# A two-layer perceiver block on eight cores: the order of the last stage is planned anew, the gelu table is loaded as a step of its own, and the norms take powers of two columns

**Profile.** The page is one execution under the profiler, slowest core; times in us unless marked ns, Lnnn a source line. Parts: engine busy times, 40 slices in busy tenths (PEclk is TensorE's granted clock), DMA queues, the critical chain, the costliest instruction groups (busy, mean ns, idle before and its releaser), DMA issues. The chain is left out here.

```text
span 244.1 us, 3894 instructions; the slowest of 8 cores (241.9 to 244.1 us)
## 1 busy us (share of the span) xinstructions
PE 185.3 (76%) x1370; PEld 143.1 (59%) x1372; DVE 136.3 (56%) x400; ACT 119.8 (49%) x313; POOL 40.9 (17%) x94
## 2 busy tenths in 40 slices
PE   7652637585715399798789998784869999989994
PEld 7330413343303299797324446463659999989993
DVE  1455577878533616953557667748464365555422
ACT  2331485949422322223267866720766553586550
POOL 2404040201121099500300002014000010100000
PEclk9985575557555559999999999996559999999999
DMA  6999999500000000000000000000000000000000
GB/s 139 261 343 322 334 345 344 189 0 0 0 1 0 0 0 4 0 3 0 0 0 4 3 0 3 0 3 1 0 0 3 0 0 4 0 23 3 0 3 21
DMA packets 2921, 14.37 MB, mean 59 GB/s; under 512 B 324, under 2 KB 1622, under 8 KB 2134
## 3 DMA queue, kind: packets, MB, share of 16 engines
q1 hardware_dynamic: 2342, 13.26, 16.5%
q10 hardware_dynamic: 560, 0.87, 1.7%
HBM read 13.86 MB, written 0.26 MB: 58 GB/s over the span
## 5 line engine op out<-in xcount | busy, mean ns | idle before, releaser
L1594 ACT ACTIVATE d_h<-d_bk,c_w 128x256 f32<-128x256 f32 x64 | 25.1, 474 | 18.3 <-PE d_bk L1488 18.3
L1504 PE MATMUL d_bk<-c_w,d_h 128*128 128x128 f32 x256 | 31.1, 275 | 0.0
L1504 PEld LDWEIGHTS d_bk<-c_w,d_h 128*128 128x128 f32 x256 | 30.0, 192 | 0.1
L1486 PE MATMUL d_bk<-d_fT_hi,c_w_hi 128*128 128x256 f32 x64 | 20.7, 323 | 0.9 <-DVE d_fT_lo L1710 0.9
L1528 ACT ACTIVATE d_prob<-d_bk,d_negtop 128x128 f32<-128x128 f32 x64 | 18.0, 381 | 4.2 <-DVE d_negtop L1657 2.2
L1487 PE MATMUL d_bk<-d_fT_lo,c_w_hi 128*128 128x256 f32 x64 | 18.5, 289 | 0.0
L1488 PE MATMUL d_bk<-d_fT_hi,c_w_lo 128*128 128x256 f32 x64 | 18.4, 288 | 0.0
L1749 DVE SCALAR_TENSOR_TENSOR c_x<-d_bk,d_comb,c_x 128x128 f32<-128x128 f32 x32 | 9.8, 347 | 13.4 <-PE d_bk L1504 13.3
L1657 DVE TENSOR_REDUCE d_negtop<-d_bk 128x4 f32<-128x512 f32 x16 | 10.6, 686 | 7.8 <-PE d_bk L1357 7.8
L596 PE MATMUL b_y<-b_h,c_w 128*128 128x256 f32 x12 | 7.2, 702 | 9.5 <-DVE b_h L731 9.5
L1486 PEld LDWEIGHTS d_bk<-d_fT_hi,c_w_hi 128*128 128x128 f32 x64 | 12.7, 198 | 1.8 <-DVE d_fT_lo L1710 1.1
(11 more groups left out here) (278 smaller groups left out, 425.1 us busy)
## 6 DMA issues: line engine op xcount, KB each, us to landing
c_w<-ffn_w SPq DMA_DIRECT2D x2, 2048.0 KB, 21.2
c_gate<-ffn_gate SPq DMA_DIRECT2D x1, 2048.0 KB, 29.2
c_up<-ffn_up SPq DMA_DIRECT2D x1, 2048.0 KB, 33.8
c_down<-ffn_down SPq DMA_DIRECT2D x1, 2048.0 KB, 38.8
c_w<-pack SPq DMA_DIRECT2D x1, 1224.0 KB, 13.8
c_w<-pack ACTq DMA_DIRECT2D x1, 594.0 KB, 11.1
...
```

The costliest lines, as they stand in the source:

```text
L1486: nc.tensor.matmul(bank, chip.w1_hi[:, e, inner], fT_hi[:, i % 2, :], start=True, stop=False)
L1504: last = nc.tensor.matmul(answer_bank(i, t), h[:, i % 2, m, t * P:(t + 1) * P], chip.w2[:, e * M + m, :], start=(m == 0), stop=(m == M - 1))
L1594: nc.scalar.activation(h[:, i % 2, m, :], pair(bank_h[m // 2])[:, m % 2, :], ACT.Gelu, bias=chip.weight("b1")[:, e * M + m:e * M + m + 1]) ...
```

**Timings so far.**

| | us |
|---|---|
| median of 3 runs | 248.24 |
| the 3 runs | 245.6, 248.24, 253.89 |
| the profiled execution | 245.84 |
| its span on the slowest core (4) | 244.1 |
| spans of the 8 cores | 241.9 to 244.1 |
| busy on core 4: TensorE, VectorE, ScalarE, GpSimd | 185.3, 136.3, 119.8, 40.9 |

**Task.**

```python
x = x + xattn(ctx, ctx, layernorm(x), mask, ...)   # "d": 16 heads of 8, 128 keys, softmax
x = x + ssm(layernorm(x), ...)                      # "e": inside, x is normed once more
x = x + moe(layernorm(x), ...)                      # "f": top 2 of 8 experts, all 8 computed
# e, inside:
x_ln = layernorm(x) * g + b;  xp, gate = split(x_ln @ W_in.T + b_in)
xc = silu(conv4(xp));  u = (xc @ W_c.T + b_c) * sigmoid(xc @ W_d.T + b_d)
y = scan(u)            # h = decay * h + u
out = (y * sigmoid(gate)) @ W_out.T + b_out + x
# f, inside, for each of the 8 experts e:
h = gelu(layernorm(x)_e @ w1[e] + b1[e]) @ w2[e] + b2[e];  out += combine[:, e] * h
```

**Modification.** It changes three things, all in the back.

1. The order. The bonus by half is replaced by a table `PRIORITY` of 104 numbers, one for a kind of task and half, which are added to the rank. Planned lengths are changed as well, and `plan` is written faster with the same rule.
2. The table of gelu is a task `table` of ScalarE that needs only the last `prob`.
3. The norms. VectorE adds the epsilon behind the statistics; GpSimd takes a power of 2 columns at once in all three blocks. The factor `(1 + eps) ** -0.5` is moved into the scale of the copy that follows (`e_xT`, `f_xT`). What the residual needs is a task `e_shift` behind `e_rstd`.

```diff
-DRAIN = {"PE": 0.22, "ACT": 0.08, "DVE": 0.08, "POOL": 0.12}
+DRAIN = {"PE": 0.18, "ACT": 0.07, "DVE": 0.07, "POOL": 0.1}
...
     def norm(st, u, *needs):
-        add(st + "stats", u, "DVE", 0.95, *needs)
-        add(st + "rstd", u, "POOL", 1.0, (st + "stats", u))
-        add(st + "norm", u, "DVE", 0.7, (st + "rstd", u))
+        add(st + "stats", u, "DVE", 1.0, *needs)
+        add(st + "rstd", u, "POOL", 0.72, (st + "stats", u))
+        add(st + "norm", u, "DVE", 0.57, (st + "rstd", u))
...
+    add("table", 0, "ACT", 1.28, ("prob", UNITS - 1))
...
-        add("e_keep", u, "DVE", 0.7, ("e_norm", u))
+        add("e_shift", u, "POOL", 1.2, ("e_rstd", u))
+        add("e_keep", u, "DVE", 0.57, ("e_norm", u), ("e_shift", u))
...
-    first = lambda n: 12.0 if half_of(n) == 0 and n[0] not in EXPERTS else 0.0
-    return plan(tasks, first)
+    return tasks
+PRIORITY = {
+    "attend1": -2.4, "b20": -6.2, "b21": -23.3, "b2_add0": -22.3, "b2_add1": 8.1, "best0": 1.1, "best1": 14.7,
...
+def back_plan():
+    return plan(back_order(), lambda name: PRIORITY.get(name[0] + str(half_of(name)), 0.0))
...
             for what, k, *rest in ORDER:
                 u = k
-                if what == "gelu" and table != "gelu":
+                if what == "table":
                     act.preload_act_table_set("gelu_and_others")
...
                     pool.wait_ge(mv_ready[st][u], 1)
-                    nc.gpsimd.tensor_scalar(ve2[:, 0, w], var, 1.0 + LN_EPS, LN_EPS * LN_EPS, ALU.mult, ALU.add)
-                    steps.done(nc.gpsimd.tensor_scalar(ve2[:, 1, w], var, 1.0, LN_EPS, ALU.mult, ALU.add))
-                    nc.gpsimd.tensor_tensor(rstd2[:, :, w], ve2[:, :, w], neghalf2[:, :, w], ALU.pow).then_inc(rstd_ready[st][u], 1)
...
+                    nc.gpsimd.tensor_tensor(twice[:, w], chip.ve[:, w], chip.neghalf[:, w], ALU.pow).then_inc(rstd_ready[st][u], 1)
+                elif what == "e_shift":
+                    steps.done(nc.gpsimd.tensor_scalar(chip.rstd[:, w], var, 1.0, LN_EPS, ALU.mult, ALU.add))
+                    steps.done(nc.gpsimd.tensor_tensor(chip.rstd[:, w], chip.rstd[:, w], chip.neghalf[:, w], ALU.pow))
+                    nc.gpsimd.tensor_scalar(keep_x[:, 0, w], chip.rstd[:, w], 1.0, 1.0, ALU.mult, ALU.add)
+                    nc.gpsimd.tensor_tensor(keep_x[:, 1, w], chip.rstd[:, w], chip.mv[:, w, 0], ALU.mult).then_inc(shift_ready[u], 1)
...
                 if what[2:] == "stats":
-                    row_stats(chip, steps, chip.x, chip.stats, chip.mv, u, mv_ready[st][u])
+                    row_stats(chip, steps, chip.x, chip.stats, chip.mv, u, aggr_ready[st][u])
+                    dve.wait_ge(aggr_ready[st][u], 1)
+                    w = slice(TPH * u, TPH * u + TPH)
+                    nc.vector.tensor_scalar(chip.ve[:, w], chip.mv[:, w, 1], LN_EPS if st == "d_" else TWICE_EPS, None,
+                                            ALU.add).then_inc(mv_ready[st][u], 1)
```

More of the change, by code:

```diff
@@ L1077, in plan @@
         way_of(name)
-    rank = {name: way[name] + bonus(name) for name in tasks}
-    seen, free, order, gaps = {}, {}, [], {}
-    waiting = list(tasks)
-    while waiting:
-        starts = {}
-        for name in waiting:
-            engine, _, needs, frees = tasks[name]
-            if all(other in seen for other in needs + frees):
-                starts[name] = max([free.get(engine, 0.0)] + [seen[other] for other in needs + frees])
-        soonest = min(starts.values())
-        name = max((n for n in starts if starts[n] <= soonest + slack), key=lambda n: rank[n])
+    rank = {name: way[name] + prior(name) for name in tasks}
+    left = {name: len(needs) + len(frees) for name, (_, _, needs, frees) in tasks.items()}
+    ready = {name: 0.0 for name in tasks if left[name] == 0}
+    seen, free, order, gaps = {}, dict.fromkeys(DRAIN, 0.0), [], {}
+    while ready:
+        starts = {name: max(free[tasks[name][0]], at) for name, at in ready.items()}
+        soonest = min(starts.values()) + slack
+        name = max((n for n in starts if starts[n] <= soonest), key=lambda n: rank[n])
         engine, length, _, frees = tasks[name]
-        gaps[name] = starts[name] - max([free.get(engine, 0.0)] + [seen[other] for other in frees])
+        gaps[name] = starts[name] - max([free[engine]] + [seen[other] for other in frees])
         free[engine] = starts[name] + length
@@ L1093, in plan @@
         order.append(name)
-        waiting.remove(name)
+        del ready[name]
+        for other in after[name]:
+            left[other] -= 1
+            if left[other] == 0:
+                ready[other] = max(seen[n] for n in tasks[other][2] + tasks[other][3])
+    assert len(order) == len(tasks)
     return order, gaps, max(seen.values())
@@ L1165, in back_order @@
             add("taps", u, "ACT", 0.9, ("project", u, c), prior("taps"), e=c)
-            add("convolve", u, "DVE", 1.55, ("taps", u, c), prior("convolve"), e=c)
+            add("convolve", u, "DVE", 1.46, ("taps", u, c), prior("convolve"), e=c)
             add("x_tanh", u, "ACT", 0.41, ("convolve", u, c), prior("x_tanh"), e=c)
@@ L1177, in back_order @@
             add("d_plus", u, "POOL", 0.4, ("d_tanh", u, f), prior("d_plus"), e=f)
-            add("scan", u, "DVE", 1.75, ("d_plus", u, f), ("drive_c", u, 1), ("gate_tanh", u), prior("scan"), e=f)
+            add("scan", u, "DVE", 1.7, ("d_plus", u, f), ("drive_c", u, 1), ("gate_tanh", u), prior("scan"), e=f)
         add("e_bias", u, "PE", 0.43, frees=(("d_tanh", u, 1),))
@@ L1187, in back_order @@
         add("logits", u, "PE", 0.4, ("f_xT", u))
-        add("best", u, "DVE", 2.2, ("logits", u))
+        add("best", u, "DVE", 1.95, ("logits", u))
         add("weight_tanh", u, "ACT", 0.25, ("best", u))
@@ L1201, in back_order @@
             add("up", u, "PE", 1.42, ("x_lo", u, e), earlier("up", 1), e=e, frees=(earlier("gelu", 1), ("prob", UNITS - 1)))
-            add("gelu", u, "ACT", 1.75, ("up", u, e), earlier("down", 2), e=e)
+            add("gelu", u, "ACT", 1.6, ("up", u, e), earlier("down", 2), ("table", 0), e=e)
             add("down", u, "PE", 1.8, ("gelu", u, e), e=e, frees=(earlier("answers", 2), ("e_xT", HALVES - 1) if i == LAST else None))
             add("answers", u, "DVE", 0.65, ("down", u, e), ("weights", u), earlier("answers", 1) if e else ("b2_add", u), e=e)
-    first = lambda n: 12.0 if half_of(n) == 0 and n[0] not in EXPERTS else 0.0
-    return plan(tasks, first)
+    return tasks
+PRIORITY = {
[15 rows of a table added]
+}
+def back_plan():
+    return plan(back_order(), lambda name: PRIORITY.get(name[0] + str(half_of(name)), 0.0))
 def stage_back(chip, out_dram):
@@ L1509, in _ @@
         def _(act):
-            table = "exp"
             act.preload_act_table_set("exp_and_others")
@@ L1513, in _ @@
                 u = k
-                if what == "gelu" and table != "gelu":
+                if what == "table":
                     act.preload_act_table_set("gelu_and_others")
-                    table = "gelu"
-                if what == "x_copy":
+                elif what == "x_copy":
                     act.wait_ge(dx_ps[u], 1)
```

50 lines of the change are left out of this document (23 added, 27 removed), and 14 rows, old and new, of the table PRIORITY.

**Forecast.** TensorE's expert stream was taken as the bound, so only the first `up`'s start and the work behind it could change: 177.4 + 56.8 = 234.2 against 240.7, 6.5 us less, giving 239.3 us; range 235.0 to 246.0, 8 in 10.

**After the run.** Run time went down by 4.3%.

| | before | after |
|---|---|---|
| median of the runs, us | 247.97 | 236.43 |
| the runs, us | 245.6, 247.7, 248.24, 253.89 | 235.93, 236.24, 236.61, 236.94 |
| the profiled execution, us | 245.84 | 236.24 |
| its span on the slowest core, us | 244.1 (core 4) | 234.5 (core 7) |
| mean granted clock of the 8 cores | 0.825 to 0.845 | 0.852 to 0.858 |

The changed kernel takes 0.9565 of the time before, with a 95% interval of 0.9493 to 0.9638. Some executions run in a slower state, with a lower granted clock on the cores of one die or both (253.89 is one), and the ratios leave these out. The forecast was 239.3; the measured 236.2 to 236.4 lies in the range given, at the figure of rival A (236.5), in which the clock stays up.

A forecast was written before the change was run, and what follows sets the result against it.

The forecast's parts named there:

- rival A: Ahead of the experts the clock stays up: first `up` at 174.6, 9.3 us less, 236.5 us; chance 0.19.
- The clock: Ahead of the first `up`: falls to 1.2 GHz near 166 to 167, back about 174, moving `up` from 174.6 to 177.4.
- 174.6: Start of the first `up` if the clock stays full, 4.8 us earlier than before.
- The norms: Shorter powers of 2 columns (0.70 against 1.01) take 0.5 us off each norm on the way.
- It fits with 0.1 to spare: Gelu table load of 1.28 us fits ScalarE's 1.40 us idle time between `o_copy` and `e_xT` of half 0.
- the two drive steps: Behind the first `up`: two drive steps of half 1 are done before it, saving 1.7 us.
- the 0.9 at the second split: Behind the first `up`: TensorE's 0.9 us wait for half 1's second split goes away.
- The 2.0 for the low clock: Behind the first `up`: the old low clock from 179.4 to 183.3 goes, saving 2.0 us.
- `best` behind the split: On VectorE, `best` (2 us) ahead of the second split, scans sharing VectorE with first splits: costs 0 to 0.5 us.
- B: Clock back only in the experts: first `up` at 179.2, 2.7 to 4.7 us less, 241.1 to 243.1; chance 0.17.
- C: Nothing gained: in tight lists small engine delays stall each other and eat 6.5 us; 244 to 248; chance 0.09.
- D: Slower: half 1's second `swish` comes late, TensorE waits at `drive_d` behind the first `up`; 246.8 to 250.2; chance 0.05.

The follow-up runs named there:

- e8: Changed kernel with the attention's second q put back behind the second energy, as before; ratio 0.9565 (0.9491 to 0.9639) to the kernel before.
- e3: Changed kernel with the gelu table loaded right ahead of the first gelu, as before; ratio 0.9564 (0.9532 to 0.9597) to the kernel before.
- e5: Changed kernel without the six dummy matmuls ahead of `f_x` of half 0; ratio 0.9613 (0.9558 to 0.9668) to the kernel before.
- e4: Changed kernel with the old norms (powers of 4 columns), keeping new order and table place; ratio 0.9692 (0.9642 to 0.9742) to the kernel before.
- e2: Kernel before with the new order alone, old norms, table at the first gelu; ratio 0.9683 (0.9636 to 0.9730) to the kernel before.
- e11: Changed kernel plus ten hole-filling dummies, with half 1's first drives moved behind the first `up`; ratio 0.9657 (0.9604 to 0.9710) to the kernel before.
- e6: Kernel before with dummy matmuls (11 and 12) filling TensorE's two holes; no ratio, profiled execution 245.32 us.
- e7: Changed kernel with three table loads instead of one at the table step; ratio 0.9802 (0.9757 to 0.9848) to the kernel before.
- e12: Changed kernel plus ten hole-filling dummies, with `best` of half 0 ahead of the first split; ratio 0.9712 (0.9640 to 0.9785) to the kernel before.

**Why the prediction came out as it did.**

The direction and the two places of the gain were right, and the sum behind the first `up` was within 0.6. One step failed, the clock, and sizes ahead of it were off.

**The clock: the step that failed.** I wrote "That is no denser than the 2.50 of 4.00 ahead of the old fall, so I expect the fall to 1.2 GHz again, near 166 to 167." It did not come, on any of 16 cores in two profiles; the clock was at 1.00 through the back. I had compared busy shares, and e8 shows two cores with equal shares of which one fell and the other not. The price was about right: 2.8 us between "174.6" and "177.4" forecast, 2.3 to 2.5 measured where the clock was lost (e8, e3). The place was near: on those cores it fell at 164.8 to 167.1 and came back at 171.6 to 173.9, where I had 166 to 167 and 174. And that it was close was right too: with the same work on TensorE, or nearly so, two (e3, e5) to eight cores (e4) lost it. Why one core keeps it and another doesn't stays open, and I can't say what would have predicted the outcome; a chance of 0.19 for rival A was too small for a case at the edge.

**Ahead of the first `up`.** Counted from the start of the back, the full-clock forecast was 56.76 (174.6 less 117.84), and 55.34 came. I began with "up to which both orders do the same work". That was wrong: `e_norm` of half 0 came 0.99 earlier (32.36 against 33.35). 0.30 of it is the second q (e8), 0.65 the norm (33.0 in e2). The drives then started 0.88 earlier (40.01 against 40.89) and took 0.70 longer to `d_tanh` for the matmuls of half 1 among them. I had the second effect (0.9) and not the first: `d_tanh` was forecast at 44.66 and came at 43.57, against 43.76 before. That is 1.1 of the 1.4. From there the walk held: 5.66 to `e_add` (forecast 5.8), 3.41 to the end of `f_norm` (3.6), 0.94 to the start of `x_e` (0.95), 1.76 from there to the first `up` (1.75). The last link was as forecast: VectorE's second `convolve` holds the split, and the split leads to the first `up`, with TensorE's own work ending within 0.1 of it (e11).

**The norms** were put at 0.5 each. Three on the way gave 1.91 at full clock (e2, core 3), 0.64 each; in the new order the power of 4 columns took 1.25 beside a `convolve` and 1.44 beside a scan, not 1.01.

**The table.** "It fits with 0.1 to spare": it ended 0.02 ahead of `e_xT` (152.15 and 1.28 against 153.45) and held it back by 0.19, which went nowhere (e3). "Removing it there is worth nothing on the path" is shown for the new order (e3). For the old one it holds at the low clock alone: with the clock held, TensorE waited 1.48 for it (e6). There was no drain (e7).

**Behind the first `up`:** 56.8 forecast, 56.18 measured. Of its terms, the two drive steps (1.7) are shown with 1.72 by e11, and the 0.9 at the second split is gone from the waits. The 2.0 for the low clock is not shown as a term of its own: in the old order a held clock saved at most 0.8 there, as it turned into a wait of 1.48 for the first gelu (e6). In the new order no such wait appears, even with the late load (e3). That the drives under the load and the gelu are what makes the difference is argued from these two, not tested. The 0.6 by which the forecast was too high I did not take apart; e2 has most of it too (56.27), so it belongs to the order. `best` behind the split, which I had costed at 0 to 0.5, cost nothing that shows.

**The start of the slowest core.** In the back the kernel gained 11.3 us on the cores compared (122.8 on core 4 before, 111.52 on core 7 after), and the profiled time only 9.6. The slowest core of the profile after entered the back at 119.42, core 4 before at 117.84: 1.6 later. Core 7 had its clock at half from 11.7 to 15.1 us, in the first block, and core 4 of the kernel before had not; in the view by stretch, after and before:

```profile
11.60:15.20 3.60, 3.32 (x10) 1.66 (x12) 0.69 (x5) 1.07 (x3) 0.00 (x0) 0.53 1.06 348
...
11.60:15.20 3.60, 1.91 (x20) 1.03 (x18) 1.52 (x9) 2.59 (x11) 0.00 (x0) 1.00 1.02 337
```

The change does not touch that block, and none of the eight cores before had it. That 236.24 lies so close to rival A's 236.5 is thus partly luck: 2.0 us less in the back and 1.6 more ahead of it.

**The rivals.** A came true. B (clock back only in the experts) is what core 2 of e5 did without the dummies. C didn't happen: no wait of TensorE behind the first `up`. D didn't either, since the second `swish` of half 1 was over at 174.86, well ahead of the second drives (176.25); e12 shows its kind of loss, a split that waits and a clock that falls with it.

**How the gain divides.** By the ratio it is 0.0435 of 247, or 10.7 us. The order alone gives 7.8. The norms and the table give 1.3 in the old order, and 2.9 on top of the new one (0.9683 to 0.9565 of 247). By e3 the table's part of these is nothing. What the norms give beyond 1.9 is the clock, which was held with them and lost on seven of eight cores without them. That the shorter power keeps the clock is what these profiles suggest and not more than that: e3 and e8 lost it with the new norms.
